# Zeroing the upper triangle of the inverse matrices on GpSimd by memsets, in place of masking the gram rows

### Which function is being tuned?

```python
q = l2norm(silu(causal_conv1d(x @ Wq, cq_w, cq_b)))/sqrt(d)   # k and v likewise
def step(S, qkvb):
    q_t, k_t, v_t, b_t = qkvb
    err = (v_t - einsum('bhk,bhkv->bhv', k_t, S)) * b_t
    S = S + einsum('bhk,bhv->bhkv', k_t, err)
    return S, einsum('bhk,bhkv->bhv', q_t, S)
o = rmsnorm(scan(step)) * nw * silu(gate)
x = x + layernorm(o @ Wo)
x = x + layernorm(mx_quantize(layernorm(x)) @ mx_quantize(W).T + bias)
```

### What was edited?

The mask `mask_rows` and the step `mask_gram` are gone. `begin_inverse` waits for the gram products themselves and transposes them unmasked. The elimination reads and writes only the part below the diagonal. After the transpose into `inv`, GpSimd sets the part above the diagonal to zero in five memsets, of blocks of side 16, 8, 4, 2 and 1, and `turn_inverse` waits for them. They stand in GpSimd's order ahead of `key_norms`. `inv` has 32 more elements per partition, so that the blocks can be addressed by one stride.

```diff
--- before.py
+++ after.py
@@ -92,7 +92,6 @@
         bias_row = sb("bias_row", [D])
         ident = sb("ident", [P])
         mask_incl = sb("mask_incl", [C])
-        mask_rows = sb("mask_rows", [C])
         minus_half = sb("minus_half", [Q4 * NC])
         plus_half = sb("plus_half", [Q4 * NC])
         minus_ident = sb("minus_ident", [P])
@@ -124,7 +123,16 @@
         v_tok = sb("v_tok", [Q4, NC, C])
         kv_tok = [sb(f"kv_tok{p}", [Q4, NC, C]) for p in range(2)]
 
-        inv = sb("inv", [C, C])
+        inv_flat = sb("inv", [C * (C + 1)])
+        inv = inv_flat[:, 0:C * C].rearrange("p (i j) -> p i j", j=C)
+
+        def upper(size):
+
+            stride = 2 * size * (C + 1)
+            blocks = inv_flat[:].rearrange("p (b s) -> p b s", s=stride)[:, :, 0:2 * size * C].rearrange("p b (i j) -> p b i j", j=C)
+            return blocks[:, :, 0:size, size:2 * size]
+
+        upper_sizes = (16, 8, 4, 2, 1)
         outer = sb("outer", [16 * 16])
         inv_t = sb("inv_t", [Q4 * NC, C])
         state = [sb(f"state{p}", [Q4, C]) for p in range(2)]
@@ -230,7 +238,7 @@
         quant_made = [signal(f"quant{n}_made", 6, WF) for n in range(NT)]
 
         kscale_made = signal("kscale_made", 2)
-        gram_masked = signal("gram_masked", Q4)
+        upper_cleared = signal("upper_cleared", len(upper_sizes))
         o_rstd_made = signal("o_rstd_made", NT)
         o_scaled_made = signal("o_scaled_made", NT)
         gated = signal("gated", NT)
@@ -397,9 +405,9 @@
             eng.wait_ge(normed["lnf"].sem, normed["lnf"].after(g, n + 1))
             eng.tensor_tensor(f_rows[g][:, n], f_rows[g][:, n], x1_rows[g][:, n], ALU.add).then_inc(out_made.sem, 1)
 
-        filled = [(ident, 0.0), (mask_incl, 1.0), (mask_rows, 1.0), (minus_half, -0.5), (plus_half, 0.5), (minus_ident, 0.0), (ones_row, 1.0), (q_term[0], 1.0),
+        filled = [(ident, 0.0), (mask_incl, 1.0), (minus_half, -0.5), (plus_half, 0.5), (minus_ident, 0.0), (ones_row, 1.0), (q_term[0], 1.0),
                   (q_term[1], 1.0), (state[0], 0.0), (hist, 0.0), (w_stage["b"], 0.0)]
-        init_pool_steps = len(filled) + 2 + 2 * H4
+        init_pool_steps = len(filled) + 2 + H4
         SPREAD_AT = (0, 2)
         SCALED_FIRST = 2
         block = ctx.enter_context(nc.Block())
@@ -1065,13 +1073,13 @@
 
             def begin_inverse(g):
 
-                dve.wait_ge(gram_masked.sem, gram_masked.after(g, Q4))
+                dve.wait_ge(gram_made.sem, gram_made.after(g, 8))
                 dve.wait_ge(invt_made.sem, invt_made.after(back(g, 1), 1))
-                dve.transpose(inv[:].rearrange("p i j -> p j i"),
+                dve.transpose(inv.rearrange("p i j -> p j i"),
                               neg_b_gram[:].rearrange("p u j -> p j u")).then_inc(inv_begun.sem, 1)
 
                 dve.wait_ge(inv_begun.sem, inv_begun.after(g, 1))
-                dve.memset(inv[:].rearrange("p i j -> p (i j)")[:, 0:C * C:C + 1], 1.0).then_inc(inv_begun.sem, 1)
+                dve.memset(inv_flat[:, 0:C * C:C + 1], 1.0).then_inc(inv_begun.sem, 1)
 
             def eliminate(g, js):
 
@@ -1092,8 +1100,9 @@
 
             def turn_inverse(g):
                 dve.wait_ge(inv_step.sem, inv_step.after(g, 2 * (C - 2)))
+                dve.wait_ge(upper_cleared.sem, upper_cleared.after(g, len(upper_sizes)))
                 dve.wait_ge(u_full.sem, u_full.after(back(g, 1), NC))
-                dve.transpose(inv_t[:].rearrange("p u i -> p i u"), inv[:]).then_inc(invt_made.sem, 1)
+                dve.transpose(inv_t[:].rearrange("p u i -> p i u"), inv).then_inc(invt_made.sem, 1)
 
                 cs = slice(0, SCALED_FIRST)
                 by_chunk = inv_t[:].rearrange("p (q c) i -> p q c i", q=Q4)[:, :, cs]
@@ -1302,14 +1311,13 @@
                                pattern=[[-1, P]], channel_multiplier=1).then_inc(init_pool, 1)
             pool.affine_select(out=minus_ident[:], in_=minus_ident[:], compare_op=ALU.not_equal, fill=-1.0, base=0,
                                pattern=[[-1, P]], channel_multiplier=1).then_inc(init_pool, 1)
-            for mask, base, sign in ((mask_incl, 0, 1), (mask_rows, -1, -1)):
-                for h in range(H4):
-
-                    r = slice(C * h, C * h + C)
-
-                    pool.wait_ge(init_pool, len(filled) + 2 + h + (H4 if mask is mask_rows else 0))
-                    pool.affine_select(out=mask[r], in_=mask[r], compare_op=ALU.is_ge, fill=0.0, base=base,
-                                       pattern=[[sign, C]], channel_multiplier=-sign).then_inc(init_pool, 1)
+            for h in range(H4):
+
+                r = slice(C * h, C * h + C)
+
+                pool.wait_ge(init_pool, len(filled) + 2 + h)
+                pool.affine_select(out=mask_incl[r], in_=mask_incl[r], compare_op=ALU.is_ge, fill=0.0, base=0,
+                                   pattern=[[1, C]], channel_multiplier=-1).then_inc(init_pool, 1)
             pool.wait_ge(init_pool, init_pool_steps)
 
             def make_rstd(name, g, n):
@@ -1343,11 +1351,11 @@
                 pool.wait_ge(z_full.sem, z_full.after(back(g, 2), NC))
                 blocks_times(kv_tok[parity(g)][:], v_tok[:], k_norm[:]).then_inc(s.sem, 1)
 
-            def mask_gram(g, q):
-
-                pool.wait_ge(gram_made.sem, gram_made.after(g, 2 * q + 1))
-                m = neg_b_gram[:, NC * q:NC * q + NC]
-                pool.tensor_tensor(m, m, mask_rows[:, None, :].broadcast_to([P, NC, C]), ALU.mult).then_inc(gram_masked.sem, 1)
+            def clear_upper(g):
+
+                pool.wait_ge(inv_begun.sem, inv_begun.after(g, 1))
+                for size in upper_sizes:
+                    pool.memset(upper(size), 0.0).then_inc(upper_cleared.sem, 1)
 
             def scale_inverse(g):
 
@@ -1402,9 +1410,6 @@
                         scale_o(pool, g2, n)
                     for n in halves:
                         gate_o(pool, g2, n)
-                if front:
-                    for q in range(Q4):
-                        mask_gram(g0, q)
                 if end or weight_half:
                     for n in halves:
                         times_scale(pool, g3, n)
@@ -1415,6 +1420,7 @@
                     if ahead:
                         for n in halves:
                             make_rstd("ln1", back(g0, -1), n)
+                    clear_upper(g0)
                     key_norms(g0)
                 if tail:
                     for n in halves:
```

### What does the profiler show before the change?

How to read it: one execution, slowest core, us unless ns; L and a number is a source line. 1 busy time by engine, 2 the same in 40 slices (tenths; PEclk the granted TensorE clock), 3 DMA queues, 4 the chain that set the end, 5 groups by cost and what they waited for, 6 DMA issues and landing times.

```text
span 728.5 us, 32897 instructions; the slowest of 8 cores (721.3 to 728.5 us)
## 1 busy us (share of the span) xinstructions
PE 574.2 (79%) x14459; PEld 395.8 (54%) x14459; DVE 585.5 (80%) x1294; ACT 300.7 (41%) x741; POOL 359.4 (49%) x467
## 2 busy tenths in 40 slices
PE   1368546978898799898988898989898997589445
PEld 0254335656665686477656755766567654465122
DVE  1666996799789979998999899979997899823673
ACT  2255303442544273347433644355435543324132
POOL 3004523261456366547674667557755774612342
PEclk9987666878889699999999999999999999569787
DMA  6700000011001000000020002000100010001001
GB/s 184 209 1 2 30 0 2 4 52 43 3 4 62 3 4 5 31 4 4 4 90 3 3 4 90 3 4 5 60 3 3 4 62 3 3 4 61 29 29 58
DMA packets 10461, 21.29 MB, mean 29 GB/s; under 512 B 976, under 2 KB 976, under 8 KB 10320
## 3 DMA queue, kind: packets, MB, share of 16 engines
q1 hardware_dynamic: 10320, 19.20, 8.3%
HBM read 15.01 MB, written 4.19 MB: 26 GB/s over the span
## 4 chain that ended last, share of the span: by engine, by line
DVE 55%; PE 25%; issue 9%; ACT 6%; POOL 3%; DMA 1%; SPq 0%; DVEq 0%; POOLq 0%; ACTq 0%
DVE inv L1090 13%; DVE outer L1086 11%; DVE acc L999 9%; PE bank L496 5%; PE bank L497 4%; PE bank L498 4%; PE bank L531 2%; PE bank L607 2%; DVE inv L1070 2%; PE chain_ps L543 2%; DVE inv_t L1096 2%; PE bank L589 2%; DVE grid_q L928 1%; DVE k_tok L1056 1%; DVE w_part L951 1%
## 5 line engine op out<-in xcount | busy, mean ns | idle before, releaser
L999 DVE SCALAR_TENSOR_TENSOR acc<-raw,params,acc 128x256 f32<-128x256 f32 x288 | 141.6, 546 | 19.4 <-ACT acc L708 19.3
L1090 DVE TENSOR_TENSOR inv<-inv,outer 128x30 f32<-128x30 f32 (+14 forms) x240 | 103.4, 431 | 7.5
L1086 DVE TENSOR_TENSOR outer<-inv 128x30 f32<-128x30 f32 (+14 forms) x240 | 88.5, 369 | 6.8
L607 PE MATMUL bank<-w_f,late_rows 128*128 128x512 f32 x128 | 68.4, 669 | 9.7 <-ACT gate L733 9.3
L589 PE MATMUL bank<-w_o,o_gated 128*128 128x512 f32 x128 | 64.9, 634 | 10.4 <-issue 10.4
L743 ACT ACTIVATE u_sb<-chain_ps 128x128 f32<-128x128 f32 x64 | 17.8, 279 | 118.1 <-PE chain_ps L543 118.0
L531 PE MATMUL bank<-kq 32*32 32x64 f32 x2048 | 57.7, 229 | 6.5 <-issue 6.4
L1364 POOL TENSOR_TENSOR o_rstd<-o_var,minus_half 128x16 f32<-128x16 f32 x16 | 48.3, 3031 | 28.8 <-DVE o_var L1112 28.8
L739 ACT ACTIVATE rhs<-chain_ps 128x128 f32<-128x128 f32 x64 | 17.7, 277 | 91.9 <-PE chain_ps L543 91.7
L531 PEld LDWEIGHTS bank<-kq 32*32 32x32 f32 x2048 | 36.7, 109 | 31.5 <-issue 30.8
L543 PE MATMUL chain_ps<-rhs,inv_t 32*32 32x32 f32 x2048 | 31.5, 201 | 25.0 <-DVE inv_t L1101 22.4
(11 more groups left out here) (178 smaller groups left out, 1602.5 us busy)
## 6 DMA issues: line engine op xcount, KB each, us to landing
x_in<-in_x_dram SPq DMA_DIRECT2D x8, 512.0 KB, 4.1
late_rows<-in_x_dram SPq DMA_DIRECT2D x7, 512.0 KB, 4.1
out_dram<-late_rows SPq DMA_DIRECT2D x12, 256.0 KB, 2.2
late_rows<-in_L_attn_Wk_dram SPq DMA_DIRECT2D x4, 256.0 KB, 6.8
late_rows<-in_L_attn_Wq_dram SPq DMA_DIRECT2D x4, 256.0 KB, 8.3
late_rows<-in_L_attn_Wv_dram SPq DMA_DIRECT2D x4, 256.0 KB, 8.9
late_rows<-in_L_attn_Wg_dram SPq DMA_DIRECT2D x4, 256.0 KB, 8.7
z_q<-in_L_ffn_weight_dram SPq DMA_DIRECT2D x2, 512.0 KB, 6.7
```

Source lines behind the costliest of these rows:

```text
L607: last = pe.matmul(b[:], x_dt[:, kc, P * n:P * n + P], w_f[:, kc], start=(kc == 0), stop=(kc == Q4 - 1))
L999: dve.scalar_tensor_tensor(a[:, m], r[:, m, j:j + G], conv_w[:, t, 2 * half + m, j:j + 1], a[:, m], ALU.mult, ALU.add).then_inc(conv_made. ...
L1086: dve.tensor_tensor(o, inv[:, j + 1:, j:j + 1].broadcast_to([P, n, j]), inv[:, j:j + 1, 0:j].broadcast_to([P, n, j]), ALU.mult).then_inc(s ...
L1090: dve.tensor_tensor(inv[:, j + 1:, 0:j], inv[:, j + 1:, 0:j], o, ALU.add).then_inc(s.sem, 1)
```

### What were the times without the change?

| | before |
|---|---|
| median of 3 runs | 730.0 us (725.44 to 735.57) |
| profiled execution | 730.29 us, its span 728.5 us |
| spans of the 8 cores | 721.3 to 728.5 us |
| VectorE busy | 585.5 us (80%) |
| TensorE matmul busy | 574.2 us (79%) |
| GpSimd busy | 359.4 us (49%) |
| ScalarE busy | 300.7 us (41%) |
| chain that ended last | VectorE 55%, TensorE 25%, issue 9%, ScalarE 6%, GpSimd 3% |
| largest lines of that chain | L1090 13%, L1086 11%, L999 9% |

### What was expected?

VectorE was taken to set the pace. Per group, masks' -0.93 us, `times_scale` +0.7 and memsets +0.2, times 8 groups, came to about 0 us: 729 us predicted, range 720 to 738, with 0.90 chance of within 2%.

### What happened to the run time?

New time over old: 1.0068, so slower.

| | before | after |
|---|---|---|
| median of 20 runs each | 726.32 us | 730.87 us |
| ratio to before | | 1.0068, 95% interval 1.0052 to 1.0084 |
| span of core 1, its TensorE clock | 721.3 us, 0.905 | 725.1 us, 0.906 |
| VectorE busy, core 1 | 586.1 us | 591.2 us |
| GpSimd busy, core 1 | 360.1 us | 340.8 us |

The kernel became 0.7% slower, by 4.5 us in the medians, although GpSimd has 19 us less to do.

A forecast was written before the change was run, and what follows sets the result against it.

The forecast's parts named there:

- VectorE sets the pace here: Where the change acts, VectorE runs almost without a gap through a group of about 75 us.
- the hand-over from GpSimd was hidden: Before the transpose into `inv`: GpSimd was past the masks over 3 us earlier, so removing the hand-over gains nothing directly.
- the masks cost 0.93 us of taps a group: Six convolution taps on VectorE: 2.46 us undisturbed, 3.39 us beside the masks; at most 7.4 us over 8 groups.
- `times_scale` would give back 0.7 us of it: On GpSimd, freed of the masks, it starts near 433 us beside the same taps, returning some 0.7 of 0.93 us.
- the move of `add_x1` onto the last tap: GpSimd's `add_x1` may hold VectorE most of 1.25 us; with memsets 2 us a group; over 2% slower: chance 0.05.
- 746 us: Kernel time if `add_x1` holds VectorE on the last tap and every memset holds it too, 2 us a group.
- the memsets would delay VectorE by 0.1 to 0.3 us: The memsets meet short eliminations and taps on VectorE, delaying them 0.1 to 0.3 us; 0.2 in the per-group sum.
- the estimated 1 us: GpSimd's five memsets: 496 elements at 0.20 us for 128 elements a partition, about 1 us a group.

### Why was the prediction wrong?

**The main cause.** The masks stood in GpSimd's fixed order ahead of `times_scale` (it multiplies the quantised rows by their scale) and `add_x1` (it adds the residual). Once they were gone, these two began earlier in the group of 256 tokens (against the start of VectorE's cast to the fp8 grid by 5.2 and 3.5 us). They moved from beside VectorE's transposes and reductions, which they do not disturb, onto the six convolution taps ahead of the last quarter of the gram products (slot 9 of the body; a tap is one `scalar_tensor_tensor` into `acc`), which they block. Those taps grew from 3.39 to between 5.05 and 5.08 us in the four groups that have both. With `times_scale` and `add_x1` held where the masks had held them, and masks still gone, the taps took 2.45 us and the kernel 719.88 us (4 runs), against 730.87 us as changed and 726 us before (its TensorE clock was 0.916 on core 1 against 0.905 before, so a part of that gain over before may be the clock's). The Trainium skill, SBUF — State Buffer, section "Who interferes with whom", has a VectorE instruction with two SBUF inputs contend with a GpSimd instruction that reads SBUF, over a port pair that it calls an exclusive lock. By that rule the taps are the exposed operations; the trace agrees, with a lone tap of 1.52 us that ended 0.27 us after the 1.27 us `add_x1` beside it.

**That VectorE sets the pace here, and that the hand-over from GpSimd was hidden: right.** The transpose into `inv` had no idle time before it in either profile. On core 1 VectorE's busy time grew by 5.1 us; the kernel grew by 0.68% of 726 us, or 4.9 us.

**That the masks cost 0.93 us of taps a group: right in size, short in reach.** The taps fell from 3.39 to 2.45 us once nothing stood beside them. That was so in six of the eight groups; in the first the masks cost the taps 0.37 us, in the second nothing. The masks also slowed the cast to the grid, from 1.38 to 1.92 us in five groups, which the forecast's sum left out.

**That `times_scale` would give back 0.7 us of it: this step failed.** The forecast took `times_scale`, run beside the same taps, to cost less than the three masks had. It cost 1.58 us: the taps are 4.03 us with it beside them and 2.45 us without. The 0.7 us is what comes out when the masks' 0.93 us is scaled by the lengths of the operations, 2.05 against 2.65 us. But of the three masks only the last two met taps; the first ran beside the cast, and its cost did not show in the taps. `times_scale` lies over the taps with almost its whole length: each of its two operations holds one tap until it is done itself, and that tap then takes 1.26 us where a free one takes 0.47 us, 0.79 us more. Twice that is the 1.58 us. A mask of 0.9 us made a tap 0.94 us long, 0.47 us more. `times_scale` also acts in 7 groups, one of which (the second) had shown no tap collision before: 2.45 us there before, 4.04 us after.

**That the move of `add_x1` onto the last tap is only the strongest other way: this was the second miss.** The forecast gave it only as the strongest way to a slower kernel and left it out of its sum. It did happen, in each of the four groups that have an `add_x1` on GpSimd, and cost up to 1.05 us each. The start was readable: in the trace of before ScalarE finished the first row that `add_x1` waits for at 436.24 us, while the taps ran to 437.11 us (433.72 + 3.39). It belonged in the sum. The time given for it, 746 us, was far too high, since it also let every memset block VectorE and counted eight groups.

**That the memsets would delay VectorE by 0.1 to 0.3 us: wrong, no cost was found.** Added to the kernel before with the masks kept, they left it at 726.34 us, ratio 1.0001 (0.9992 to 1.0010), and the elimination at 431 ns. They took 5.3 us of GpSimd over eight groups, 0.67 us a group instead of the estimated 1 us. The same section of the Trainium skill leaves out of that contention the GpSimd instructions that only write SBUF; the run agrees.

**The sum with the measured terms.** On VectorE: `times_scale` 7 x 1.58 = +11.1 us, `add_x1` 4 x 1.05 = +4.2 us, masks on the taps 6 x 0.93 + 0.37 = -6.0 us, cast -3.2 us, query term (a `tensor_scalar` that `add_x1` had slowed) -1.0 us, memsets 0. That is +5.1 us, as VectorE's busy time shows, against 4.9 us by the ratio. The forecast's terms came to about nothing, so it said 729 us, no change, where a loss was measured. That 730.87 us lies so near to 729 us is luck: the forecast started from 730.0 us, the median of three runs of the kernel before, and over 20 runs that kernel takes 726.32 us.

### What carries over to other kernels?

An operation that is removed from an engine with a fixed order also removes a delay: list what stood behind it, find the new start of each from what it truly waits for, and look at what the other engine runs at that moment. Where GpSimd has slack and VectorE has none, a wait that only chooses where GpSimd idles can be worth more than the work that was taken off it: here one wait, behind which GpSimd idled 3.41 us in the group shown, turned a loss of 0.68% into a gain of 0.85%. Price a collision operation by operation and not by a share of lengths: a tap that starts beside a blocking GpSimd operation costs what is left of that operation at its start, less about 0.2 us. That gives 1.05 us for `add_x1` (1.25 us left), 0.78 us for each half of `times_scale` (0.98 us left) and 0.47 us for a mask (0.67 us left), as measured. Another 20 taps a core are held beside the division by the scale and `scale_o`, at 0.79 us each; by my estimate that is 16 us, and no run tried to move them.

### What did the runs show of the hardware?

- A convolution tap that is held ends about 0.28 us after the GpSimd operation beside it, whatever that operation's length (0.72 to 1.55 us here, on all 8 cores).
- A VectorE operation with one SBUF input can be blocked as well. The query term (a `tensor_scalar` of 32 elements) took 0.20 us with no large GpSimd operation beside it, 0.52 us before, and 1.10 us where an `add_x1` ran beside it. The cast of 2 x 512 elements took 0.75 us with nothing beside it (second group, with `times_scale` and `add_x1` held), 1.38 us beside the end of `gate_o` (GpSimd's gating product), and 1.92 us with a mask behind that. The Trainium skill, SBUF — State Buffer, section "Who interferes with whom", counts `tensor_scalar` among the operations that can take the shared ports; these numbers agree, also for an fp8 output.
- Blocking goes both ways, and mildly for GpSimd: `times_scale` took 2.35 us for its two operations beside the taps and 2.05 us beside transposes.
- Operations with a PSUM input (`take_gram`, L1047 and L1050 before) and the transpose into `k_tok` kept their lengths beside the GpSimd operations that they met: 0.38 to 0.43 us and 1.23 to 1.25 us before, after, and with both operations held.
